# Gates, roots and zeros in front of an attention loop, router steps and expert products in and behind it: one reordering

**Trace summary.** One profiled execution on the slowest core, in us unless ns is written; L12 is line 12 of the kernel. 1 busy time (PEld: TensorE's weight loads), 2 busy tenths in 40 slices (PEclk: granted clock), 3 DMA queues, 4 the chain that ended last, 5 costly groups with the idle time before them and its releaser, 6 DMA issues.

```text
span 240.9 us, 4754 instructions
## 1 busy us (share of the span) xinstructions
PE 189.6 (79%) x1750; PEld 136.1 (56%) x1750; DVE 175.1 (73%) x455; ACT 135.0 (56%) x271; POOL 112.0 (47%) x205
## 2 busy tenths in 40 slices
PE   0489865998584948766979988987978885899993
PEld 0368644888341748652434534534636774798883
DVE  4678889899889587869857796886566565749252
ACT  2236755929885638435767668768792347350200
POOL 8131677994497057831587885785040031000000
PEclk9999999999978579999999999999999999999999
DMA  5996040000000000000000000000000000000000
GB/s 168 345 369 257 0 155 24 0 3 0 1 3 0 0 0 3 3 3 0 3 1 4 0 3 1 0 3 0 3 1 3 0 1 3 0 3 22 24 22 22
DMA packets 4461, 8.75 MB, mean 36 GB/s; under 512 B 514, under 2 KB 3026, under 8 KB 4052
## 3 DMA queue, kind: packets, MB, share of 16 engines
q1 hardware_dynamic: 3636, 7.78, 8.8%
q10 hardware_dynamic: 800, 0.63, 0.9%
HBM read 7.89 MB, written 0.52 MB: 35 GB/s over the span
## 4 chain that ended last, share of the span: by engine, by line
PE 30%; DVE 25%; POOL 18%; issue 11%; ACT 10%; DMA 2%; SPq 1%; POOLq 0%; DVEq 0%; ACTq 0%
PE ps L1364 26%; POOL gate_pt L541 6%; PE ps L1373 5%; POOL w L431 3%; POOL rstd L410 2%; DMA wf<-weights_dram 2%; DVE stats L851 2%; DVE hid_xm L1010 2%; POOL spread L528 2%; DVE amax L1085 2%; DVE ka_mem L1051 1%; DVE mx L1202 1%; ACT gate_pt L811 1%; POOL vareps L407 1%; DVE moments L857 1%
## 5 line engine op out<-in xcount | busy, mean ns | idle before, releaser
L1202 DVE TENSOR_REDUCE mx<-ps 128x2 f32<-128x512 f32 x64 | 41.9, 686 | 13.8 <-PE ps L1364 13.5
L811 ACT ACTIVATE gate_pt<-ps 128x512 f32<-128x512 f32 x64 | 36.6, 603 | 9.7 <-PE ps L1364 9.6
L1364 PE MATMUL ps<-w,hid_xm 128*128 128x256 f16 (+1 forms) x288 | 28.7, 255 | 0.5 <-DVE hid_xm L1010 0.5
L541 POOL TENSOR_SCALAR gate_pt<-ka_mem 32x256 f16<-32x256 f16 x64 | 25.5, 398 | 4.4 <-issue 0.2
L1364 PE MATMUL ps<-gate_pt,half_c 128*128 128x512 f16 x64 | 24.2, 380 | 3.3 <-issue 1.9
L1364 PEld LDWEIGHTS ps<-w,hid_xm 128*128 128x128 f16 x288 | 24.5, 98 | 2.9 <-POOL w L423 0.7
L1364 PE MATMUL ps<-qb,gate_pt 128*128 128x256 f16 x128 | 24.7, 275 | 0.2 <-ACT gate_pt L811 0.2
L1364 PE MATMUL ps<-gate_pt,hid_xm 128*32 128x256 f32 x256 | 20.2, 390 | 0.9 <-ACT gate_pt L811 0.9
L1364 PEld LDWEIGHTS ps<-qb,gate_pt 128*128 128x128 f16 x128 | 9.8, 97 | 14.9 <-issue 8.8
L410 POOL TENSOR_TENSOR rstd<-vareps,halfs 128x2 f32<-128x2 f32 (+1 forms) x19 | 15.8, 833 | 1.6
L528 POOL TENSOR_SCALAR spread<-mx 128x16 f16<-128x16 f32 x32 | 5.9, 203 | 21.5 <-DVE mx L1202 16.1
(11 more groups left out here) (222 smaller groups left out, 510.4 us busy)
## 6 DMA issues: line engine op xcount, KB each, us to landing
stage<-weights_dram SPq DMA_DIRECT2D x2, 1024.0 KB, 11.1
wf<-weights_dram SPq DMA_DIRECT2D x4, 256.0 KB, 8.6
wf<-mask_dram SPq DMA_DIRECT2D x1, 1024.0 KB, 4.8
eb_oT<-ffw_dram SPq DMA_DIRECT2D x1, 768.0 KB, 8.0
ctx_in<-ctx_rows_dram ACTq DMA_DIRECT2D x4, 128.0 KB, 5.5
x_in<-x_dram SPq DMA_DIRECT2D x4, 128.0 KB, 3.2
gate_pt<-ctx_cols_dram SPq DMA_DIRECT2D x1, 512.0 KB, 8.5
out_dram<-ctx_in SPq DMA_DIRECT2D x4, 128.0 KB, 1.7
```

What stands on the lines that cost most here:

```text
L541: ins = nc.gpsimd.tensor_scalar(kz[part, n % KRING, k], ka[part, b, quad], 1.0, 0.0, ALU.mult, ALU.add)
L811: nc_act(pt[:, head % PRING].rearrange("p t n -> p (t n)"), ps[:, 2 + head % 2, :], ACT.Exp, scale=DK ** -0.5).then_inc(sig["probs"], 1)
L1202: V.tensor_reduce(mx[:, b, head:head + 2, t], score_bank(4 * n + i).rearrange("p (h n) -> p h n", h=2), AX.X, ALU.max).then_inc(sig["smax" ...
L1364: return nc.tensor.matmul(dst, lhsT, rhs, start=start, stop=stop, skip_group_check=True)
```

**Old kernel.**

| what | value |
|---|---|
| median of 3 runs | 244.88 us (243.72 to 244.91) |
| the profiled execution's own time | 242.69 us |
| its span | 240.9 us |
| TensorE busy (matmuls) | 189.6 us, 79% |
| VectorE busy | 175.1 us, 73% |
| ScalarE busy | 135.0 us, 56% |
| GpSimd busy | 112.0 us, 47% |
| chain that ended last | PE 30%, DVE 25%, POOL 18%, issue 11%, ACT 10% |

**Reference program.**

```python
# B, T, D = 4, 256, 128
x = x + local_attention_and_relu_ffn(layernorm(x), ctx)       # block 1
# block 2: weights rounded to -1, 0, 1, activations rounded to 8 bits
gate = silu(bitlinear(layernorm(x), w_gate)); up = bitlinear(layernorm(x), w_up)   # 128 -> 512
x = x + bitlinear(gate * up, w_down)                          # rounds gate*up by its row's maximum
# block 3: 16 heads of 8; queries from x, keys and values from ctx
q = layernorm(x) @ Wq + bq; k = ctx @ Wk + bk; v = ctx @ Wv + bv
p = softmax(where(mask == 0, -1e9, q @ k.T / sqrt(8)))
x = x + (p @ v) @ Wo + bo
# block 4: one of 8 experts for each token
h = layernorm(x)
gates = softmax((h @ w_red) @ (wg / max(norm(wg), 1e-4)).T)
idx, score = argmax(gates), max(gates)
x = x + (gelu(h @ W1[idx] + b1[idx]) @ W2[idx] + b2[idx]) * score
```

**Modification.** No arithmetic changes except that the attention's roots are taken for two batches at once. In front of the loop: all gate units go ahead of the first rounding, transposes and columns; the first second-half keys come before the last down product; the zeros of the separated keys are cleared in two halves; residuals and statistics run by pairs. GpSimd does the six router steps ahead of the first shift, and the late roots move from quads 7 and 11 to the end of 6 and 10. Behind the loop: pair masks, the last normalised rows and one expert product change places. The diff, cut to its core:

```diff
-         (LN_ATT, (0,)), (LN_ATT, (1,)), (LN_ATT, (2,)), (LN_ATT, (3,)),
+         (LN_ATT, (0, 1)), (LN_ATT, (2, 3)),
-POOL_ROOTS = (7, 11)
+POOL_ROOTS = (6, 10)
@@ gpsimd @@
             for b in range(B):
                 pool.wait_ge(sig["ascale"], nth_scale(b, 2))
                 nc.gpsimd.tensor_scalar(g[:, b, 0], ...).then_inc(sig["q2"], 1)
-            pool.wait_ge(sig["kscale"], 2)
-            nc.gpsimd.memset(kz[:, :, :, :], 0.0).then_inc(sig["zeros_ready"], 1)
-            for b in range(B):
-                rstd_of(LN_ATT, b)
+                if b % 2 == 1:
+                    pool.wait_ge(sig["g"], TILES * (b + 1))
+                    nc.gpsimd.memset(kz[:, b - 1:b + 1], 0.0).then_inc(sig["zeros_ready"], 1)
+            rstd_of(LN_ATT, 0, 1)
+            rstd_of(LN_ATT, 2, 3)
...
             pool.wait_ge(sig["kz_ready"], KRING)
+            for step in range(6):
+                router_part(step)
             shift_rows(0)
             shift_rows(1)
             for n in range(B * QUADS):
-                if n in POOL_ROOTS:
-                    rstd_of(LN_MOE, POOL_ROOTS.index(n))
-                    rows_shift(LN_MOE, POOL_ROOTS.index(n))
                 if n + 2 < B * QUADS:
                     shift_rows(n + 2)
                 if n + KRING < B * QUADS:
...
-                if n < 3:
-                    router_part(2 * n)
-                    router_part(2 * n + 1)
+                if n in POOL_ROOTS:
+                    rstd_of(LN_MOE, POOL_ROOTS.index(n))
+                    rows_shift(LN_MOE, POOL_ROOTS.index(n))
                 if n in M1_AT:
                     split_lo_quarter("m1", 9, M1_AT.index(n))
@@ scalar @@
+            gate(4)
+            gate(5)
             round_gated(0)
             round_gated(1)
-            gate(4)
-            gate(5)
+            gate(6)
+            gate(7)
             gated_columns(0)
-            gate(6)
             gated_columns(1)
-            gate(7)
             round_gated(2)
             round_gated(3)
             gated_columns(2)
             gated_columns(3)
-            split_hi("m2")
-            for b in range(B):
-                key_hi(b, 1)
-            act.wait_ge(sig["resmask"], 2)
-            for b in range(B):
-                ...
+            key_hi(0, 1)
+            act.wait_ge(sig["resmask"], 2)
+            query_columns(0)
+            query_columns(1)
+            for b in range(1, B):
+                key_hi(b, 1)
+            split_hi("m2")
+            query_columns(2)
+            query_columns(3)
...
             gelu(0)
-            tail_rows(3)
             onehot_copy(2, 1)
             gelu(1)
+            tail_rows(3)
             tail_act(3, 4)
@@ vector @@
+            ffn_residual(0)
+            ffn_residual(1)
+            att_stats(0)
+            flags()
+            att_rows(0)
+            att_rows(1)
+            ffn_residual(2)
+            ffn_residual(3)
+            att_stats(2)
+            key_lo(0, 1)
+            query_columns_lo(0)
+            query_columns_lo(1)
+            key_lo(1, 1)
+            att_rows(2)
+            att_rows(3)
+            key_lo(2, 1)
+            key_lo(3, 1)
+            query_columns_lo(2)
+            query_columns_lo(3)
...
             masked_tokens(1)
-            pair_masks(0)
-            pair_masks(1)
             tail_dve(3, 0)
             tail_dve(2, 5)
             tail_dve(3, 1)
+            pair_masks(0)
+            pair_masks(1)
             gates(0)
@@ tensor @@
             gate_up(4)
             gate_up(5)
+            gate_up(6)
+            gate_up(7)
             gated_turned(0)
             gated_turned(1)
-            gate_up(6)
-            gate_up(7)
             down(0)
             down(1)
             gated_turned(2)
             gated_turned(3)
             down(2)
+            keys(0, 1)
             down(3)
-            for b in range(B):
+            query_turned(0)
+            query_turned(1)
+            for b in range(1, B):
                 keys(b, 1)
+            query_turned(2)
+            query_turned(3)
...
             pe.wait_ge(sig["w_lo_pool"], 14)
+            outputs(0, 0)
             tail_step(3, 4)
-            outputs(0, 0)
+            hidden(2, 0)
             tail_step(3, 5)
-            hidden(2, 0)
+            outputs(0, 1)
             tail_step(3, 6)
             onehot_columns(3, 0)
             hidden(2, 1)
             onehot_columns(3, 1)
-            outputs(0, 1)
             outputs(1, 0)
```

More of the change, by code:

```diff
@@ L542, in separated_keys @@
                 ins.then_inc(sig["kz_ready"], 1)
-            pool.wait_ge(sig["zeros_ready"], 3)
+            pool.wait_ge(sig["zeros_ready"], 4)
             pool.wait_ge(sig["ln_rstd"], nth_root(LN_ATT, B - 1))
@@ L735, in gated_columns, with query_columns @@
                        bias=-MAGIC).then_inc(sig["q2T_ready"], 1)
+            def query_columns(b):
+                act.wait_ge(sig["turned"], nth(T_QUERY, b))
+                nc_act(colsA[:, 0, b], bank(b, 0)[:, 0:T], ACT.Copy).then_inc(sig["cols_hi"], 1)
+            gate(4)
+            gate(5)
             round_gated(0)
             round_gated(1)
-            gate(4)
-            gate(5)
+            gate(6)
+            gate(7)
             gated_columns(0)
-            gate(6)
             gated_columns(1)
-            gate(7)
             round_gated(2)
@@ L748, in _ @@
             gated_columns(3)
-            split_hi("m2")
-            for b in range(B):
-                key_hi(b, 1)
-            act.wait_ge(sig["resmask"], 2)
-            for b in range(B):
-                act.wait_ge(sig["turned"], nth(T_QUERY, b))
-                nc_act(colsA[:, 0, b], bank(b, 0)[:, 0:T], ACT.Copy).then_inc(sig["cols_hi"], 1)
+            key_hi(0, 1)
[4 more added lines that the diff above has]
+                key_hi(b, 1)
+            split_hi("m2")
+            query_columns(2)
+            query_columns(3)
             for b in range(B):
@@ L1156, in _, with flags, ffn_residual @@
             down_scales(2)
[L1157 to L1163, removed]
-            for b in range(B):
+            def flags():
+                dve.wait_ge(sig["colmask"], 1)
+                V.tensor_tensor(flag_f[:, 0:2], mask_sums[0:1, 0:2], mask_sums[0:1, 2:4], ALU.add).then_inc(sig["flag_ready"], 1)
+                dve.wait_ge(sig["flag_ready"], 1)
+                V.scalar_tensor_tensor(flag_f[:, 2:3], flag_f[:, 0:1], -T / (4 * BIG), flag_f[:, 1:2], ALU.mult, ALU.add)\
+                    .then_inc(sig["flag_ready"], 1)
+                dve.wait_ge(sig["flag_ready"], 2)
+                V.tensor_copy(flag_i[:, :], flag_f[:, 2:3]).then_inc(sig["flag_ready"], 1)
+            def ffn_residual(b):
                 dve.wait_ge(sig["down_mm"], b + 1)
@@ L1171, in _, with att_stats, att_rows, query_columns_lo @@
                 ins.then_inc(sig["x2"], 1)
[L1172 to L1181, removed]
-                ln_rows(LN_ATT, b, lambda t: x2[:, b, t])
[L1183 to L1187, removed]
+            def att_stats(first):
+                for b in (first, first + 1):
+                    dve.wait_ge(sig["x2"], b + 1)
+                    ln_stats(LN_ATT, b, lambda t: x2[:, b, t])
+                for b in (first, first + 1):
+                    ln_moments(LN_ATT, b)
+            def att_rows(b):
+                ln_rows(LN_ATT, b, lambda t: x2[:, b, t])
+            def query_columns_lo(b):
                 dve.wait_ge(sig["cols_hi"], nth(C_QUERY, b))
                 lo_part(colsA[:, 1, b], bank(b, 0)[:, 0:T], colsA[:, 0, b], "cols_ready")
+            ffn_residual(0)
[17 more added lines that the diff above has]
+            query_columns_lo(3)
             def query_lo(b):
@@ L1584, in down, with query_turned @@
                 ins.then_inc(sig["down_mm"], 1)
+            def query_turned(b):
+                pe.wait_ge(sig["rows_ready"], nth(R_ATT, b))
+                for t in range(TILES):
+                    ins = transposed(bank(b, 0)[:, t * P:(t + 1) * P], rows[:, b, t])
+                ins.then_inc(sig["turned"], 1)
             gate_up(4)
             gate_up(5)
+            gate_up(6)
+            gate_up(7)
             gated_turned(0)
             gated_turned(1)
-            gate_up(6)
-            gate_up(7)
             down(0)
```

**Outcome.** The kernel now needs 4.9% less time.

The changed kernel took 232.39 us (231.44 to 233.03, 4 runs) against 244.30 us (243.06 to 244.91) of the kernel before: ratio 0.9506, 95% interval 0.9456 to 0.9555, 11.9 us less. The profiled execution took 231.92 us with a span of 230.1 us, 10.8 us under the span of before.

What follows compares the result with a forecast made beforehand. A serial chain was taken to bound the time ahead of the loop, GpSimd its first quads, TensorE's gaps the tail. 2.5 + 0.5 + 1.5 + 1.0 + 3.5 = 9.0 us off 244.88, rounded to 8: 237.0 us, range 233.5 to 241.0.

Steps and rivals of the forecast that it cites:

- Gates before transposes: Ahead of the loop: most early transposes leave the chain and fill TensorE's 3.12 us wait, 2.5 us.
- Paired roots and halved zeros: Ahead of the loop: paired roots and clearing half the zeros later let keys start sooner, some 0.5 us more.
- Router steps out of the first quads: In the loop: six router steps fit GpSimd's 5.50 us idle before the first shift; two first quads regain 1.5 us.
- Late roots ahead of the weight part: In the loop: two late roots skip a 1.16 us weight part, ScalarE's rows come sooner, 1 us for both.
- Behind the loop: Behind the loop: only TensorE's gaps of 1.10, 2.83 and 1.10 us count; the tail gains 3.5 us.
- the first gap, two thirds of the second and the third: Tail: pair masks leave the first, an expert product fills two thirds of the second, the hidden product can hide the third.
- Rounding 9.0 down to 8 for waits on VectorE: Whole kernel: some savings of the loop may turn into waits on VectorE, so 9.0 us is cut to 8.
- The range: Whole kernel: predicted 237.0 us, range 233.5 to 241.0; chances 0.93 faster, 0.04 the same, 0.03 slower.
- The way to slower: Gates delay first transposes past the gain, router holds first shift by 2 us, later products gap more: 247 us; slower 0.03.

Runs made afterwards that it cites:

- the four parts: Kernel before with only one part of the change each: in front of the loop 243.34 us, router's steps 243.01, late roots 243.14, behind the loop 240.70.
- front's part: Kernel before with only the changes in front of the loop (gates, keys, paired roots, halved zeros, residuals by pairs): 243.34 us, ratio 0.9913.

**Why the prediction was right in kind and too small.**

Main cause of the outcome: the engines wait less in four stretches of one serial chain, and these savings add. In the traces they are 3.0 us before the loop, in part by a higher clock of TensorE, 1.8 and 2.0 us in it, and 4.25 us behind it; the span falls from 240.9 to 230.1 us. Made alone, the four parts took 243.3, 243.0, 243.1 and 240.7 us against 245.1 of the kernel before; by their ratios that is 2.1 + 1.5 + 2.4 + 4.6 = 10.6 us. Each of these four is uncertain by 1.1 to 2.3 us either way, so their sum by timing alone could be 3 us off; that the savings add rests on the traces, where each part alone shortens its own stretch. The timed change gave 11.9 us at first and 9.5 us in a second measurement. The two intervals, 0.9456 to 0.9555 and 0.9531 to 0.9694, share what answers to about 11 us, as the traces of before and after have it. The mean granted clock was 0.970 to 0.978 in the first measurement of the changed kernel and 0.953 to 0.956 in the second; where in 9.5 to 11.9 us the true value lies stays open.

**Gates before transposes (predicted 2.5 us).** Right, and undersized. With the order of gates and gate products alone changed, the kernel took 241.7 us, ratio 0.9886, and the first scores came 3.4 us sooner, counted from a mark ahead of everything that the change touches (the gate product of the late pair's second unit). TensorE no longer waits 3.12 us ahead of the late transposes (the 16 of batches 2 and 3): they start 2.2 us sooner by the order, and take 1.9 instead of 3.3 us. The second is the clock: before, TensorE had been busy 0.21 us of 2 and then ran the transposes at a granted 0.50 (1.2 GHz); afterwards it was granted 1.00 (2.4 GHz). The prediction had only the order. The Trainium skill, "TensorE: Matmul & The Clock Gate", section "What's actually happening", says that throttling is the default and activity releases it; at the late transposes the traces agree, with 0.50 after the nearly idle stretch and 1.00 where down products and transposes follow one another.

**Paired roots and halved zeros (predicted 0.5 us, as the keys may start sooner).** Wrong. The keys did start sooner, 17.2 instead of 17.8 us after the mark, but they did not hold the chain: the query products on TensorE started later, 20.1 instead of 19.2 us, behind gaps of 1.60 and 0.49 us for VectorE's rows and 0.53 us more. So the first shift is 31.1 us after the mark in the changed kernel (31.9 in its front's part alone and 32.1 in its second trace, both with low-clock stretches), 30.7 us with the gate order alone, and 34.1 us before. They added nothing. Which piece costs the 0.45 us, if any does, is not shown, as no kernel had one of them alone. The two terms together, 3.0 us, came out at 3.0 by luck, one error against another.

**Router steps out of the first quads (predicted 1.5 us).** Right. With them alone ahead of the first shift, the two intervals between shifts that had held them fell by 1.8 us (3.40 us each instead of 4.38 and 4.22), 1.6 us of it remained at the last shift, and the ratio was 0.9937. The steps take 4.6 us and fit in the idle time ahead of the first shift, which still waited 1.87 us in the changed kernel and 0.56 us with this move alone.

**Late roots ahead of the weight part (predicted 1 us for both).** Of the waits, this is the term that was most mis-sized. The wait of ScalarE fell from 1.30 to 0.28 us at one root and from 1.31 to 0.29 at the other, and 1.0 us each came through between the shifts, with this move alone as in the whole change: 2.0 us by the traces, and 2.4 us (1.1 to 3.7) by the ratio with this move alone. The chain of waits passed through that root and the weight part ahead of it, so the 1.16 us weight part had to be counted nearly in full; the prediction took half without a row for it.

**Behind the loop (predicted 3.5 us).** Undersized by 0.75 us. The gaps of 1.10, 2.83 and 1.10 us became 0, 1.08 (of another product, for VectorE's masked gelu) and 0: TensorE idles 3.95 us less, and the remaining 0.3 us is busy time (54.72 instead of 55.02 us from the last shift to the last expert bias). Which of the three moves closed which gap was not measured one by one; together, and alone in the kernel, they shortened that stretch by the same 4.24 us. The prediction's own words, the first gap, two thirds of the second and the third, sum to 4.1 us; it wrote 3.5.

**Rounding 9.0 down to 8 for waits on VectorE.** Wrong, and the step that failed outright. From the fifth to the ninth shift the intervals are those of before within 0.05 us, and the saving of 4.5 us at the fifth shift is 4.46 at the ninth. No saving came back as a wait. Without the rounding and the cut of the tail the sum was 9.6 us; with the roots at full size 10.6 us, or about 234. What is left to the 11.0 us of the traces lies in the router's steps (1.8 instead of 1.5) and in the stretch behind the loop.

**The range** (233.5 to 241.0 us) held 234.91 us of the second measurement and missed 232.39 us of the first. Every term at its traced size gives 244.88 - 11.0 = 233.9 us, still inside; that the first measurement fell below 233.5 is spread between executions on top of the terms. Of the kernel before, the traced execution lay 1.6 us under its median, of the changed one 0.5 us, and so 10.8 us by the trace are 11.9 us by the medians. The lower edge left no room for that: the part of the kernel that no line of the change touches moved by 3 us among eight traces.

**The way to slower** (transposes delayed past the gain, a late first shift, more gaps in later products) did not occur as a whole. The early transposes did start later, 80.39 instead of 77.85 us, but it was the late ones that the chain waited for, and these came 1.96 us sooner.

**What to carry to other kernels.**

Where one serial chain runs through several stages, count a wait that ends last in each stage at the full length that the moved work frees, and add them; cut a term only for a row that shows what would take it back. Ask of each engine that sits idle ahead of its work what the order of issue could put there, and of TensorE also at which clock it comes out of the idle stretch. Before giving a range, look at how much the stretch ahead of the change moves between executions.

**What the runs showed of the hardware.**

The granted clock of TensorE falls at different places in executions of nearly the same instructions. From 30 to 50 us, where all kernels are alike, the traces of before and after have 1.00; of the six others three have 0.83 from 30 to 40 us (among them that of the router's steps alone), two 0.66 and one 0.83 from 40 to 50 us. The same gate product starts at 76.2 and 76.5 us in the first two traces and between 77.2 and 79.3 us in the six. Here are TensorE's windows of 10 us for the kernel before:

```profile
30.00:40.00 10.00, 6.55 (x73) 1.00 0.31 107
40.00:50.00 10.00, 8.56 (x73) 1.00 0.00 1
```

And for the kernel with the router's steps alone moved:

```profile
30.00:40.00 10.00, 8.08 (x74) 0.83 0.31 107
40.00:50.00 10.00, 7.66 (x66) 1.00 0.01 2
```

The count is nearly equal and the busy time 1.5 us longer. What makes the clock fall there in one execution and not in another stays open.

GpSimd's power took longer with more elements: on 128x2 0.70 us, on 128x4 1.01 us, on 128x8 1.64 us. A pair of roots in one instruction is 0.4 us cheaper than two. One root is an exception in both kernels. In the kernel before, on the timelines of GpSimd and VectorE:

```profile
196.62 2.36 DVE L1312 TENSOR_TENSOR hid_xm<-half_c,ka_mem 128x2048 f16<-128x2048 f16 x2
...
197.97 1.57 POOL L410 TENSOR_TENSOR rstd<-vareps,halfs 128x2 f32<-128x2 f32 x1
```

The root took 1.57 us on the same 128x2, and the small step ahead of it 1.07 instead of 0.19 us, while VectorE ran its products on 128x2048 f16. That this is the cause is not shown. This root stands on the way to the rows that ended TensorE's gap of 2.83 us.

The Trainium skill, "Perfetto Trace Analysis", section "GPSIMD Engine Instruction", calls the duration of a GpSimd instruction unreliable and advises the distance between starts. Here both tell the same within 0.1 us: the power that takes 1.64 us is followed by the next instruction 1.72 us after its start.
